# Delta-rule recurrence: the buffer refill moved to the head of the half chunk, Pool's key and query copies spread over the segment, decay steps one piece later

### Which function is being tuned?

```python
q, k, v = (silu(causal_conv(x @ W.T, taps) + b) for W in (Wq, Wk, Wv))   # 8 heads, DK 64, DV 128; k * DK**-0.5
a = sigmoid(x @ Wa.T + ba)            # decay of each value channel
beta = sigmoid(x @ Wb.T + bb)         # one rate per head
for t in range(1024):                 # S: batch, head, DK x DV
    err = k_t @ S - v_t
    S = a_t * S - beta_t * outer(k_t, err)
    o_t = q_t @ S
o = layernorm(o) * ln_w + ln_b
y = (o * sigmoid(x @ Wg.T)) @ Wo.T
```

### What was edited?

Four things change in the recurrence. In `BOTH`, item a1 moves from the last slot of j = 1 to the first of j = 2, and a3 from the last slot of j = 2 to the first of j = 3. ScalarE's `put_back` moves from behind the ring's last slot to behind the first `keep` of the half chunk; its diagonals move from the ends of j = 3 and 4 to those of j = 5 and 6, and at the end of j = 4 a Silu of one column is added, whose result nothing reads. The 16 copies of Pool, made together in j = 6 before, are made as 8 (keys) in j = 2, 4 (queries) in j = 3 and 4 in j = 6. Three of VectorE's decay steps come one piece later: steps 0, 1 and 2 of the first half in pieces 9, 10 and 11 instead of 8, 9 and 10. Piece 11 also adds wo, and stands between the outputs and the state update of j = 2.

```diff
--- before.py
+++ after.py
@@ -253,6 +253,7 @@
         var_rows = sb("var_rows", [P, PART])
         rstd = sb("rstd", [P, H])
         rate_rows = sb("rate_rows", [H, N])
+        ready = sb("ready", [P, NS])
         rates_dram = nc.dram_tensor("rates_dram", (2, H, N), F32).ap()
         var_dram = nc.dram_tensor("var_dram", (2, 4, PART), F32).ap()
         rstd_dram = nc.dram_tensor("rstd_dram", (2, P, H), F32).ap()
@@ -278,9 +279,9 @@
         BY_DVE = ("wo",) + PRODUCTS
 
         BOTH = [["k0.0"], ["k0.1"], ["k1.0"], ["k1.1", "p0"],
-                ["q0.0"], ["q0.1"], ["b", "a0"], ["n", "a1", "p1"],
-                ["wo.0"], ["wo.1"], ["a2"], ["a3", "p2"],
-                ["g0.0"], ["g0.1"], ["c0"], ["p3"],
+                ["q0.0"], ["q0.1"], ["b", "a0"], ["n", "p1"],
+                ["a1", "wo.0"], ["wo.1"], ["a2"], ["p2"],
+                ["a3", "g0.0"], ["g0.1"], ["c0"], ["p3"],
                 ["g1.0"], ["g1.1"], ["c1"], ["p4"],
                 ["var", "q1.0"], ["q1.1"], ["v0.0"], ["v0.1", "p5"],
                 ["v1.0"], ["v1.1"], ["v2.0"], ["v2.1", "p6"],
@@ -450,7 +451,7 @@
                 nc.vector.tensor_tensor(tile, tile, bank(ring, f, "wo")[:, 0:C].unsqueeze(1), ALU.add).then_inc(S["ring_dve"], 1)
             if not pre:
                 return
-            decay_steps = {8: (0, 0), 9: (1, 0), 10: (2, 0), 12: (3, 0), 16: (0, 1), 17: (1, 1), 18: (2, 1), 19: (3, 1)}
+            decay_steps = {9: (0, 0), 10: (1, 0), 11: (2, 0), 12: (3, 0), 16: (0, 1), 17: (1, 1), 18: (2, 1), 19: (3, 1)}
             if q in decay_steps:
                 decays_piece(dve, ch, ring, f, nx, *decay_steps[q])
             inverse_steps = {13: [(1, 0)], 14: [(0, 0), (2, 0)], 15: [(3, 0)], 20: [(4, 0)], 21: [(5, 0)],
@@ -565,6 +566,20 @@
                     nc.gpsimd.tensor_copy(dst, src).then_inc(S["copied"], 1)
             pool.wait_ge(S["copied"], 16 * f + 8 * (h + 1))
 
+        def pool_spread(pool, ring, f, nx, queries, groups, source, keys, copies):
+
+            wait_kept(pool, ring, f, source)
+            pool.wait_ge(S["near_done"], 3 * (f + 1))
+            pool.wait_ge(S["k_kept"], keys)
+            for h in range(2):
+                rows = slice(DK * h, DK * h + DK)
+                for g in groups:
+                    src = qk[rows, g + (0 if queries else G), :, :].rearrange("p b (c i s) -> p (b c) i s", i=NB, s=BK)
+                    dst = kq[rows, nx, :, :, queries, :, g, h, :].rearrange("p b c i s -> p (b c) i s")
+                    nc.gpsimd.tensor_copy(dst, src).then_inc(S["copied"], 1)
+                copies += len(groups)
+                pool.wait_ge(S["copied"], copies)
+
         def scan(ch, multiply, f, nx):
 
             both_d = di[:, nx:nx + 2, :, :]
@@ -833,9 +848,12 @@
                         scan(ch, nc.gpsimd.tensor_tensor, f, nx)
                     if j == 6:
                         pool_rstd(pool, ch, both, f)
+                    if j == 2 and f < NS - 1:
+                        pool_spread(pool, both, f, nx, 0, range(G), "k1", B * pc + pb, 16 * f)
+                    if j == 3 and f < NS - 1:
+                        pool_spread(pool, both, f, nx, 1, range(G // 2), "q0", B * pc + pb, 16 * f + 8)
                     if j == 6 and f < NS - 1:
-                        pool_prepare(pool, both, f, nx, 0, (S["k_kept"], B * pc + pb))
-                        pool_prepare(pool, both, f, nx, 1)
+                        pool_spread(pool, both, f, nx, 1, range(G // 2, G), "q1", B * pc + pb, 16 * f + 12)
                     if j == 7 and f < NS - 1:
                         pool_values(pool, both, f, nx, 0)
                         pool_values(pool, both, f, nx, 1)
@@ -861,6 +879,8 @@
                     y, cy = 1 - x, cc - 1 + x
                     if cy >= 0:
                         keep(cy, y, 2)
+                    if cc >= 1:
+                        put_back(cc - 1, x)
                     ring(0)
                     keep(cc, x, 0)
                     ring(1)
@@ -869,12 +889,12 @@
                     keep(cc, x, 1)
                     ring(2)
                     ring(3)
-                    if cc >= 1:
-                        put_back(cc - 1, x)
                     if j == 0:
                         act_norm(act, both, f)
-                    if j in (3, 4) and f < NS - 1:
-                        act_diagonal(act, f, 1 - f % 2, j - 3)
+                    if j == 4 and f < NS - 1:
+                        nc.scalar.activation(ready[:, f:f + 1], cst["eps"][:, 0:1], ACT.Silu)
+                    if j in (5, 6) and f < NS - 1:
+                        act_diagonal(act, f, 1 - f % 2, j - 5)
                 keep(last_chunk, 1, 2)
                 keep(last_chunk, 1, 3)
 
```

### What does the profiler show before the change?

How to read it: one execution, slowest core, us unless ns; L and a number is a source line. 1 busy time by engine, 2 the same in 40 slices (tenths; PEclk the granted TensorE clock), 3 DMA queues, 4 the chain that set the end, 5 groups by cost and what they waited for, 6 DMA issues and landing times. The chain is left out here.

```text
span 1926.7 us, 42128 instructions
## 1 busy us (share of the span) xinstructions
PE 1698.9 (88%) x15318; PEld 1438.6 (75%) x15318; DVE 1402.2 (73%) x3422; ACT 1002.4 (52%) x2618; POOL 703.8 (37%) x1037
## 2 busy tenths in 40 slices
PE   4599999899999999999988598999999999988795
PEld 3477778787887878777776465788888888768794
DVE  4688777877788777887774475677777777754577
ACT  2355655555555655555543354566666666641353
POOL 5455345543555335543451121122222222223553
PEclk9799999999999999999988798999999999998798
DMA  6122331223222332323311793111111111123222
GB/s 215 54 55 64 75 86 49 69 62 81 66 55 65 74 86 53 69 64 75 86 48 21 164 123 1 24 34 35 35 34 35 34 34 35 34 45 108 58 85 76
DMA packets 168772, 123.69 MB, mean 64 GB/s; under 512 B 44372, under 2 KB 148888, under 8 KB 167672
## 3 DMA queue, kind: packets, MB, share of 16 engines
q1 hardware_dynamic: 166072, 115.87, 28.1%
q0 software_dynamic: 2496, 5.13, 0.8%
HBM read 102.83 MB, written 18.12 MB: 63 GB/s over the span
## 5 line engine op out<-in xcount | busy, mean ns | idle before, releaser
L590 POOL TENSOR_TENSOR kfull<-kt,pair_rows 128x512 f32<-128x512 f32 x128 | 143.4, 1121 | 517.6 <-ACT kt L378 513.9
L358 PE MATMUL ps<-xT,taps 128*128 128x128 f32 x2048 | 277.7, 279 | 0.1
L850 ACT COPY wt<-ps 32x128 f32<-32x128 f32 x512 | 131.2, 256 | 263.9 <-PE ps L745 257.7
L1658 POOL TENSOR_TENSOR b_yT<-b_yT,b_recipT 64x256 f32<-64x256 f32 x128 | 110.0, 859 | 431.0 <-ACT b_yT L1609 422.4
L358 PEld LDWEIGHTS ps<-xT,taps 128*128 128x128 f32 x2048 | 259.4, 197 | 7.6 <-issue 7.2
L893 DVE TENSOR_TENSOR prod<-ps,mt 128x128 f32<-128x128 f32 x512 | 147.4, 288 | 78.4 <-PE ps L756 62.8
L1676 DVE TENSOR_REDUCE b_nmax<-ps 128x1 f32<-128x128 f32 (+7 forms) x256 | 194.1, 758 | 8.8
L745 PE MATMUL ps<-ident,w 128*128 128x128 f32 x512 | 162.9, 318 | 35.0 <-ACT wt L850 18.5
L896 DVE TENSOR_REDUCE w<-prod 128x32 f32<-128x128 f32 x512 | 146.6, 286 | 17.5
L1603 ACT ACTIVATE b_prob_long<-ps,b_nmax 128x1024 f32<-128x1024 f32 (+3 forms) x128 | 122.1, 954 | 70.7 <-DVE b_nmax L1676 70.7
L745 PEld LDWEIGHTS ps<-ident,w 128*128 128x128 f32 x512 | 87.9, 172 | 85.1 <-DVE w L896 74.5
(11 more groups left out here) (302 smaller groups left out, 3834.6 us busy)
## 6 DMA issues: line engine op xcount, KB each, us to landing
decay<-ends_dram SPq DMA_DIRECT2D x256, 128.0 KB
b_recipT<-recips_dram SPq DMA_DIRECT2D x64, 256.0 KB, 3.8
gn<-near_dram SPq DMA_DIRECT2D x32, 384.0 KB, 6.8
slots_dram<-zero SPq DMA_DIRECT2D x1, 9216.0 KB, 65.4
rr<-rates_dram SPq DMA_DIRECT2D x32, 256.0 KB, 4.5
sq<-rstd_dram SPq DMA_DIRECT2D x16, 512.0 KB, 3.7
wtap<-in_taps SPq DMA_DIRECT2D x4, 1024.0 KB, 11.7
f_w<-in_f_w SPq DMA_DIRECT2D x2, 2048.0 KB, 10.6
```

The source lines that it names most:

```text
L358: mm = pe.matmul(part, lhsT=taps[:, tap, t * P:(t + 1) * P], rhs=xT[:, :, columns(at_next) - LOOK + tap:columns(at_next) - LOOK + tap + TS ...
L590: nc.gpsimd.tensor_tensor(kfull[:, n % 4, :, :], kt[:, n % 2, :].unsqueeze(1).to_broadcast([P, G, P]), cst["pair_rows"][:, :].unsqueeze(2) ...
L850: nc.scalar.copy(wt[rows, b, :], ps[rows, 2, 0:P]).then_inc(wt_kept[b], 1)
```

### How fast was the old version?

| What | Number |
|---|---|
| time, median of 3 | 1912.18 us |
| profiled execution | 1928.56 us, span 1926.7 us |
| a window inside the recurrence, 400 to 610 us: PE, DVE, ACT, POOL busy | 193.28, 167.99, 118.31, 96.27 us of 210 |
| granted clock of TensorE in that window | 1.00 |
| one segment (8 half chunks) in the trace | about 57 us |
| ScalarE's L850, all 32x128 copies | x512, mean 256 ns |
| Pool's 16 copies of keys and queries (L565) of one segment | 4.98 us, beginning at 552.43 us |
| ScalarE's copy of the state into PSUM (L854) | mean 610 ns |
| ScalarE's diagonal (L526) | mean 1160 ns |

### Did it help?

Change in run time: -2.2%.

The kernel after takes 1869.52 us (median of 4 runs, 1868.75 to 1874.21) against 1912.29 us of the kernel before (4 runs beside them): a ratio of 0.9782, 95% interval 0.9768 to 0.9797, or 42.8 us less.

A forecast was written before the change was run, and what follows sets the result against it. TensorE was taken as busy over nine tenths of the recurrence, leaving only its short waits to win. Terms -11 -14 -2 +10 +1 = -16 us gave 1896 us, with 1880 to 1913 us in 8 of 10 cases.

The forecast's parts named there:

- Pool's copies leave j = 6 and 7, so the values come some tenths earlier at the segment's end; I count 2 us.: At the segment's end, Pool's values come some tenths earlier once its copies leave j = 6 and 7: 2 us won.
- The 11.1 us wait of the product goes: At a1's old slot in j = 1, p1 no longer needs the decay activations' bank: 11 us won.
- the late state update costs 10 us: In j = 2, decay step 2 (second instruction 0.69 us) precedes the state update: 0.7 us in 14 segments, 10 us lost.
- Half of the 17.9 and 10.2 us that block copies cost, 14 us: At half-chunk seams and j = 5, moved state copy and earlier table load halve TensorE's waits ended by ScalarE: 14 us won.
- A block copy held up by a3 in j = 3, 1 us: In j = 3, a3 stands ahead of a block copy: 0.1 us each, 1 us lost.
- Pool's copies run beside the decay steps of j = 2 and 3 and stretch them: Rival: Pool stretches VectorE in j = 2 and 3, 2 us or more per segment; about 1921 us; slower by over 0.3%: 0.12.

### Why the prediction had the direction and not the size

A segment is 64 time steps, worked in eight half chunks, j = 0 to 7; "6 to 7" is the time from the state update in j = 6 to that in j = 7.

**The main cause.** The 42.8 us are the end of several short holds of the same chain (ScalarE's block copy, VectorE's solve and state update, TensorE's next half chunk), 2.89 us in each segment of 61.44 us, and they survive only because Pool's copies were spread in the same change. With everything changed but Pool's sixteen copies left together, the kernel took 1910.7 us, as long as before (1910.9 us, ratio 1.0003): the time won earlier in the segment was given back at its end, where VectorE's last two steps ran beside Pool (1510 and 1474 ns on average instead of 628 and 615). Its last four together took 5.31 instead of 3.53 us, the 1.78 us a segment that 6 to 7 grew by. TensorE's wait behind them grew from 0.58 to 1.43 us, and behind it the granted clock fell in 11 of 14 segments (to 0.50 where it was read): 1.1 us a segment in 7 to 0.

**"Pool's copies leave j = 6 and 7, so the values come some tenths earlier at the segment's end; I count 2 us."** This is the step that failed most. The place was right and the size was not: alone the spreading won 7.0 us (1903.8 against 1910.8 us), since a VectorE step ahead of the state update no longer ran beside Pool's values (632 ns instead of 1507, of which about half came back in the step before it). That step was read before the forecast (1.51 us beside Pool's values), but it served only for a fear about j = 2 and 3 (below), and not for the end of the segment, where it stands. And a term for Pool alone could not show its main role, which is to let the rest of the change pay: 41 us inside the whole.

**"The 11.1 us wait of the product goes, and the late state update costs 10 us": about nothing net.** With the two decay items and the decay steps moved alone the kernel won 13.7 us. The charge had the right mechanism and roughly the right size (TensorE waits 0.55 us at the end of j = 2, and its waits for the state update rose from 14.2 to 21.3 us). The size is in part luck: the charge counts the moved step's second instruction (0.69 us) only, and its first one (0.42 us) now stands ahead of the state update too. The gain was undersized, an estimated 21 us: the eight activations held up not only the product that the waits name but also the copy of the transposed keys, which began 0.51 us after its transpose and now 0.04 us after it, and VectorE's mask behind that copy, whose waits fell from 65.4 to 40.3 us. No run separates the two items.

**"Half of the 17.9 and 10.2 us that block copies cost, 14 us."** The halving had no row behind it. The state's copy alone won 14.2 us, at the ends of the half chunks where the norm and the first diagonal also stand, and the table load that an unused activation brings ahead of j = 5 won 13.4 us in the kernel after (without it 1882.9 us): 28 us, about twice the term. That the load stood between the block copies of j = 5 was read rightly; that the shorter j = 5 could meet Pool later was not seen. In the kernel before, with the state's copy moved too but Pool's copies together, the same early load cost 14.3 us (1915.7 with it, 1901.4 without). Moving the diagonals won nothing by itself: copy and diagonals moved gave the same segment, 60.44 us, as the copy alone, 60.43 us, and a median of 1901.4 against 1896.7 us.

**"A block copy held up by a3 in j = 3, 1 us."** Undersized, and a3 was given a cost only, though its leaving the end of j = 2 also freed something there: with the decay items and steps moved alone, the interval from 2 to 3 fell from 7.28 to 6.64 us (the later state update also starts it later, and no run separates the two). It is 6.96 us in every kernel that has the state's copy moved as well, 0.32 us more, or 5 us in 15 segments. In the timeline of the kernel after the state's copy and the four activations now stand together ahead of that block copy; this is read from the trace, and no run isolates it.

**The sum as measured.** 13.7 + 14.2 + 7.0 + 13.4 - 5 = 43 us, against 42.8 us. It adds up only when the early load is priced inside the kernel after; priced alone in the kernel before the same parts give 21 us. Each of the timed terms is uncertain by about 3 us, and the 5 us come from no run of their own, so an agreement this close is luck.

**"Pool's copies run beside the decay steps of j = 2 and 3 and stretch them": did not happen.** VectorE's two-input decay steps took 681 and 692 ns on average after, 682 and 692 before. They did meet: in the kernel after, a step of 0.68 us began at 503.91 us, inside four of Pool's copies (503.50 to 504.98 us), and it was Pool's four copies that took 1.48 us, against 1.25 us at the end of the segment. A copy takes Pool about 0.3 us, one of its two instructions on the values 1.2 to 1.7 us. The 1921 us of this path did not follow from its own terms either: 2 us against 1.8 us in 15 segments are 3 us, which gives 1915 us.

### What carries over to other kernels?

A move that shortens one stretch shifts all that follows against an engine that runs by its own timetable: before counting a gain, look at the next place where VectorE and a long instruction of Pool meet, and price parts inside the whole as well as alone. Read every stretched instruction on the path to the end as a term of the sum of its own. A wait names only the last link of what is held up; when a busy queue delays it, the copies and masks behind it are delayed too, and halving a sum of waits without a row for it is a guess.

### What did the runs show of the hardware that was not expected?

- A VectorE instruction with two inputs from SBUF that began 0.06 us after Pool's took 1.46 us instead of 0.62; beginning 0.04 us before it, it took 0.61 us and Pool's took 1.48 instead of 1.04. A shift of a tenth of a microsecond decides which engine pays. Beside Pool's power of 128x8 elements (1.67 us), begun 0.50 us earlier, such an instruction kept its 0.50 us.
- A TensorE wait of 1.42 to 1.47 us at the end of a segment was followed by a lower granted clock in 22 of 42 segments of three kernels (0.50, which is 1.2 GHz, for about 3 us in the one that was read finely), with 1.3 to 1.6 us more in that interval, and in the other 20 by none; with waits of about 0.58 us there the clock stayed at 1.00.
- The table load took 1.28 us, and the next activation began 0.01 us after it. The Trainium skill (ScalarE: Activation LUTs, the section on what a table load costs) puts a switch at about 2.66 us, with a drain of 1.38 us; no such drain shows in this trace, and the measurement decides.
